# One load of the input instead of two, its cast on VectorE, and the normalisation on VectorE alone

**Trace summary.** One profiled execution on the slowest core, in us unless ns is written; L12 is line 12 of the kernel. 1 busy time (PEld: TensorE's weight loads), 2 busy tenths in 40 slices (PEclk: granted clock), 3 DMA queues, 4 the chain that ended last, 5 costly groups with the idle time before them and its releaser, 6 DMA issues.

```text
span 1123.8 us, 11188 instructions; the slowest of 8 cores (1115.8 to 1123.8 us)
## 1 busy us (share of the span) xinstructions
PE 880.3 (78%) x3914; PEld 358.8 (32%) x3914; DVE 464.3 (41%) x660; ACT 103.6 (9%) x123; POOL 94.6 (8%) x90
## 2 busy tenths in 40 slices
PE   2338107999968997505549999999999999999992
PEld 0003002333344331100003334444444444444441
DVE  1248793003331007275872334444444444444441
ACT  1221002220002220511220000000000000000000
POOL 1011381000000000000000000000000000000244
PEclk8659557999978996855559999999999999999996
DMA  6844600003040003000000030304040404040376
GB/s 133 222 96 76 122 0 1 1 14 62 1 75 1 1 8 68 0 0 1 1 0 1 1 62 13 64 12 69 7 74 2 75 1 75 1 75 1 92 244 226
DMA packets 23301, 55.60 MB, mean 49 GB/s; under 512 B 4752, under 2 KB 4752, under 8 KB 22224
## 3 DMA queue, kind: packets, MB, share of 16 engines
q0 software_dynamic: 16160, 29.68, 16.0%
q1 hardware_dynamic: 4208, 12.63, 4.0%
q10 hardware_dynamic: 2880, 12.58, 3.0%
HBM read 76.18 MB, written 8.39 MB: 75 GB/s over the span
## 4 chain that ended last, share of the span: by engine, by line
PE 64%; DVE 18%; DMA 11%; issue 3%; ACT 2%; DVEq 1%; POOL 0%; POOLq 0%; ACTq 0%
PE PS L167 64%; DMA ar<-x_fm 6%; DVE scr_b L177 6%; DMA y<-fpool 5%; DVE ar L177 5%; DVE srow L177 3%; DVE reps L177 1%; ACT bpool L184 1%; DVE qrow L177 1%; ACT qrow L184 1%; DVEq L176 1%; DVE crow L177 0%; DVE drow L177 0%; DVE bpool L177 0%; DVE fpool L177 0%
## 5 line engine op out<-in xcount | busy, mean ns | idle before, releaser
L167 PE MATMUL PS<-ar 128*128 128x512 bf16 (+1 forms) x3200 | 705.0, 378 | 21.6 <-DVE ar L177 8.4
L167 PEld LDWEIGHTS PS<-ar 128*128 128x128 bf16 x3200 | 304.0, 100 | 386.4 <-issue 56.3
L177 DVE SCALAR_TENSOR_TENSOR ar<-PS,lc,ar 128x512 bf16<-128x512 f32 x256 | 192.2, 751 | 251.0 <-PE PS L167 251.0
L177 DVE CAST ar<-PS 128x512 bf16<-128x512 f32 x96 | 66.4, 692 | 94.2 <-PE PS L167 90.6
L167 PE MATMUL PS<-ar,ones_c_b 128*1 128x512 bf16 x64 | 23.7, 509 | 56.6 <-ACT bpool L184 56.2
L198 POOL DMA_DIRECT2D ar<-we x8 | 7.0, 874 | 670.3 <-PE PS L167 670.3
L184 ACT ACTIVATE ar<-PS 128x512 bf16<-128x512 f32 x64 | 38.2, 597 | 94.5 <-PE PS L167 94.5
L191 POOL TENSOR_TENSOR fpool<-ar,fpool 128x1024 f32<-128x1024 bf16 x16 | 34.2, 2136 | 91.5 <-DVE ar L177 64.1
L177 DVE TENSOR_TENSOR ar<-fpool,ar 128x2048 bf16<-128x2048 f32 x8 | 18.3, 2292 | 56.5 <-DMA fpool<-x_fm 28.7
L167 PE MATMUL PS<-bpool,wg_sb 64*128 64x512 bf16 x32 | 18.7, 584 | 28.0 <-DVE ar L177 28.0
L167 PE MATMUL PS<-drow,ones_b 1*128 1x512 bf16 x8 | 4.4, 554 | 44.1 <-DVE crow L177 35.2
(11 more groups left out here) (111 smaller groups left out, 331.3 us busy)
## 6 DMA issues: line engine op xcount, KB each, us to landing
ar<-we POOLq DMA_DIRECT2D x8, 2048.0 KB, 15.5
fpool<-x_tm SPq DMA_DIRECT2D x16, 512.0 KB, 4.2
y<-fpool ACTq DMA_DIRECT2D x16, 512.0 KB, 4.2
ar<-x_fm POOLq DMA_DIRECT2D x8, 512.0 KB, 7.3
fpool<-x_fm ACTq DMA_DIRECT2D x4, 1024.0 KB, 7.4
fpool<-x_fm SPq DMA_DIRECT2D x4, 1024.0 KB, 8.1
ar<-wk_t POOLq DMA_DIRECT2D x1, 2048.0 KB, 15.2
ar<-wv_t POOLq DMA_DIRECT2D x1, 2048.0 KB, 14.3
```

The source lines that it names most:

```text
L167: i = eng.matmul(out, l, r, start=start, stop=stop)
L177: getattr(eng, name)(*a, **k).then_inc(S["dv"], 1)
```

**Old kernel.**

| What | Value |
|---|---|
| time, median of 2 runs | 1125.91 us (1124.85 to 1126.98) |
| the profiled execution's own time | 1125.55 us |
| its span, slowest core (all cores) | 1123.8 us (1115.8 to 1123.8) |
| granted TensorE clock of that core, mean | 0.860 of full speed |
| busy: PE / DVE / ACT / POOL | 880.3 / 464.3 / 103.6 / 94.6 us |
| chain that ended last: PE / DVE / DMA | 64% / 18% / 11% |
| first chunk's cast load issued | 3.12 us |
| last sum over features done | 78.26 us |
| first instruction of the xn stage on VectorE | 132.18 us |
| last of it on VectorE | 173.70 us |

**Computes.**

```python
xn = _layernorm(x)                       # over the 1024 features
# attention branch, on xn
qkv = xn @ w_qkv.T + b_qkv               # q: silu, k: softmax over tokens
kv  = einsum('bhnd,bhne->bhde', k, v)
out = _layernorm(q @ kv) * sigmoid((xn @ w_g1.T + b_g1) @ w_g2.T + b_g2)
attn = out @ w_out.T + b_out
# expert branch, on xn: top 2 of 8 by logits = xn @ Wr.T, capacity 769
ffn = sum over the two chosen experts of weight * (xn @ We[e])
y = x + attn + ffn
```

**Patch.** The casting DMA of every chunk is gone; VectorE casts `fbuf` to `xhi` instead, ahead of the subtraction that it had already. ScalarE and TensorE wait for that cast. The loop over the chunks now stands behind the 13 weight and constant loads of queue d2 (among them `wk` and `wv`), whose issue no longer waits for the x chunks. In the xn stage the odd blocks of 512 tokens, which GpSimd computed beside VectorE, are VectorE's as well; the arithmetic is the same.

```diff
-                for h in range(HC):
...
-                    t_xf_h.append(dma(qf, fbuf,
-                                      x_fm[128 * h:128 * (h + 1), :]))
-                    t_xbf.append(dma("d2", xhi[:, h, :],
-                                     x_fm[128 * h:128 * (h + 1), :]))
-                    w("scalar", "d2", t_xbf[h])
...
                 t_wrhi = dma("d2", wr_hi[:], wr_t.rearrange("(c p) e -> p c e", p=128))
                 dma("d2", ltri_sb[:], ltri)
...
                 t_wv = dma("d2", wkv[:, 1, :, :], wv_t.rearrange("(c p) o -> p c o", p=128))
                 dma("d2", wg1_sb[:], wg1_t.rearrange("(c p) o -> p c o", p=128))
                 t_wg = dma("d2", wg2_sb[:], wg2_t)
+
+                for h in range(HC):
+                    qf = "d1" if h % 2 == 0 else "d3"
+                    fbuf = fpool[:, :] if h % 2 == 0 else fpool2[:, :]
+                    if h >= 2:
+                        w(OWN[qf], "dv", t_xlo_h[h - 2])
+                    t_xf_h.append(dma(qf, fbuf,
+                                      x_fm[128 * h:128 * (h + 1), :]))
+                    w("vector", qf, t_xf_h[h])
+                    t_xbf.append(dve("tensor_copy", xhi[:, h, :], fbuf))
+                    w("scalar", "dv", t_xbf[h])
+                    if h >= 2:
+                        w("scalar", "pe", t_stats_h[h - 2])
+                    t_sq_h.append(act("activation", bpool2[:, h % 2, :],
+                                      xhi[:, h, :], AF.Square))
+                    t_xlo_h.append(dve("tensor_tensor", xlo3[:, h, :],
+                                       fbuf, xhi[:, h, :], ALU.subtract))
+                    if h == 0:
+                        w("tensor", "gp", t_const_gp)
+                    w("tensor", "dv", t_xbf[h])
+                    w("tensor", "ac", t_sq_h[h])
...
                 w("vector", "dv", t_reps)
-                w("gpsimd", "dv", t_reps)
                 for tb in range(TB):
                     sl = slice(512 * tb, 512 * (tb + 1))
-                    op = dve if tb % 2 == 0 else gps
-                    scr = tmpb if tb % 2 == 0 else tmpb2
                     for h in range(HC):
-                        op("tensor_tensor", scr[:, :], xhi[:, h, sl],
-                           reps[:, 0, sl], ALU.mult, inc=False)
-                        op("tensor_tensor", xn[:, h, sl], scr[:, :],
-                           reps[:, 1, sl], ALU.add, inc=(h == HC - 1))
...
+                        dve("tensor_tensor", tmpb[:, :], xhi[:, h, sl],
+                            reps[:, 0, sl], ALU.mult, inc=False)
+                        dve("tensor_tensor", xn[:, h, sl], tmpb[:, :],
+                            reps[:, 1, sl], ALU.add, inc=(h == HC - 1))
+                    t_xn_tb.append(c["dv"])
...
-                        w("tensor", t_xn_tb[tc // 4][0], t_xn_tb[tc // 4][1])
+                        w("tensor", "dv", t_xn_tb[tc // 4])
```

More of the change, by code:

```diff
@@ L260, in program @@
                 t_wg = dma("d2", wg2_sb[:], wg2_t)
+                t_xbf = []
+                t_stats_h = []
+                t_sq_h = []
+                t_xlo_h = []
+                t_xf_h = []
+                for h in range(HC):
[18 more added lines that the diff above has]
+                    w("tensor", "ac", t_sq_h[h])
+                    for tb in range(TB):
+                        mm(bank(tb)[0:1, :], ones_c_b[:, 0:1],
+                           xhi[:, h, 512 * tb:512 * (tb + 1)],
+                           start=(h == 0), stop=(h == HC - 1))
+                    for tb in range(TB):
+                        mm(bank(4 + tb)[0:1, :], ones_c_b[:, 0:1],
+                           bpool2[:, h % 2, 512 * tb:512 * (tb + 1)],
+                           start=(h == 0), stop=(h == HC - 1), inc=(tb == TB - 1))
+                    t_stats_h.append(c["pe"])
+                t_stats_pe = c["pe"]
+                t_xlo = c["dv"]
                 w("vector", "gp", t_const_gp)
@@ L343, in program @@
                 w("vector", "dv", t_reps)
-                w("gpsimd", "dv", t_reps)
                 for tb in range(TB):
                     sl = slice(512 * tb, 512 * (tb + 1))
-                    op = dve if tb % 2 == 0 else gps
-                    scr = tmpb if tb % 2 == 0 else tmpb2
                     for h in range(HC):
-                        op("tensor_tensor", scr[:, :], xhi[:, h, sl],
-                           reps[:, 0, sl], ALU.mult, inc=False)
-                        op("tensor_tensor", xn[:, h, sl], scr[:, :],
-                           reps[:, 1, sl], ALU.add, inc=(h == HC - 1))
-                    t_xn_tb.append(("dv" if tb % 2 == 0 else "gp", c["dv" if tb % 2 == 0 else "gp"]))
+                        dve("tensor_tensor", tmpb[:, :], xhi[:, h, sl],
[3 more added lines that the diff above has]
+                    t_xn_tb.append(c["dv"])
                 t_xn = c["dv"]
-                t_xn_gp = c["gp"]
                 w("gpsimd", "dv", t_xn)
```

**Forecast.** The prediction took the chain of waits in the first 174 us, where TensorE mostly waits, as the bound: 1125.9 - 5 (load stage) - 8.6 (normalisation stage) = 1112 us, range 1102 to 1121.

**Effect.** The edit saved 1.2% of the run time.

The kernel after takes 1112.59 us (median) where the kernel before takes 1125.27 us; the ratio is 0.9879, 95% interval 0.9864 to 0.9894, that is 11.9 to 15.3 us less. It is faster, by less than 2%. Two runs of after, at 1147 and 1149 us, had one die at a lower clock; they are in the median but not in the ratio, so that the ratio gives 13.6 us less and the two medians only 12.7.

The account below looks back on a forecast made before the run.

Parts of the forecast that it names:

- Size of that term: Normalisation (xn) stage: 64 VectorE instructions at 0.43 us take 33 us where 32 at 1.3 took 41.6, 8.6 us less.
- The load stage: x loads up to the last sums: f32 loads replace eight casting loads, ending at 73 to 79 us, likeliest 5 us earlier.
- The rival that was named: Load stage: weights loading beside x stretch every pair to 20 us, stage ends at about 100 us, kernel takes 1138 us.
- Behind it nothing changes: From the k projection on, behind the normalisation stage: the same matmuls, only shifted in time, no change claimed.

**Why the prediction was right.**

The forecast was 1112 us; 1112.59 us was measured, 13.6 us less than before (11.9 to 15.3).

**Main cause.** The gain comes from two places ahead of the k projection, of about equal size. The normalisation stage ran slower on two engines than on one: beside GpSimd, VectorE needs 1.2 us for a 128x512 bf16 product, alone 0.425 us. And eight casting loads, one after another on GpSimd's queue, left the chain. On the mean of the 8 cores the sums over features end 6.6 us earlier (69.9 against 76.5), and the stretch from there to the end of the normalisation is 6.6 us shorter (87.7 against 94.3). With the normalisation on VectorE alone, as the only change to the kernel before, it took 1121.6 us (ratio 0.9965, 0.995 to 0.9979); with the loads changed alone, 1120.9 us (0.9956, 0.9941 to 0.997). The two make 8.9 of the 13.6 us. Up to the end of the normalisation, though, they nearly add: in one profiled execution of each, that mark came 5.6 us earlier on the mean with the one, 6.8 with the other and 13.2 with both. What is missing lies behind it, in work that is the same in all of them and took 948.0 to 951.4 us, and in which core is the slowest; why these vary is not shown.

**GpSimd slows VectorE.** The prediction said that the two slow one another, and had it from a subtraction: the same VectorE form averages 685 ns over the whole run of before and 1205 ns in this stage, which leaves 0.43 us where GpSimd is idle. The trace of after has 425 ns. That it is GpSimd's activity and not the operands was shown by giving GpSimd 32 products on a buffer of its own during the stage: VectorE went back to 1.19 us, to 0.42 us when GpSimd stopped, and the kernel took 1136.0 us. The other direction does not hold for these products: GpSimd's took 1.15 us beside them, and as long while VectorE copied out of PSUM instead. In the kernel before both engines started an instruction every 1.29 us (GpSimd at 133.50, 134.80, 136.09, VectorE at 133.75, 135.04, 136.33): VectorE finished one for each of GpSimd's. The sum needed only VectorE's part.

The Trainium skill states in the GPSIMD Engine Reference, section "Key points", that GpSimd shares its SBUF interfaces with VectorE, with contention for VectorE instructions that have two SBUF inputs. This trace agrees: the products have two such inputs, and took 1.19 us beside GpSimd's work on other data and 0.42 us without it.

**Size of that term.** Forecast 8.6 us; measured 7.4 us on the profiled cores (41.6 us before, 34.2 after), and 6.6 us on the mean of all cores, in which a faster cast ahead of the stage is counted too. The step that was off: 64 instructions follow one another every 0.535 us ((161.74 - 127.51)/64), where 0.43 plus 0.09 was assumed; and the core whose rows were read was the one that lost most in that stage before (95.4 us from the sums to the end of the normalisation, 94.3 on the mean).

**The load stage.** Forecast: first chunk in at 16 us, three pairs of 14 to 16 us, the last chunk 8, cast, square and sums 7, the first and the last two figures without a working. That sum gives 73 to 79 us, and the 5 us that went into the forecast are its lower end; its middle would have given 2. Measured in the profiled core: 15.9, then about 12, 12 and 16 (the second chunk of each pair is taken up at 28.2, 39.8 and 56.0 us), 10.9 and 7.1 us, in all 73.95 us, 4.3 us earlier. The chain that was forecast, ScalarE issuing an odd chunk's load only behind the cast of the even one, is what the trace shows (issue at 17.53 us, cast at 16.05), and it does cost time: with every load issued as soon as its buffer was free the sums came 6.0 us earlier on the mean and the kernel took 1106.8 us. The pairs without `wk` beside them were faster than assumed and the loads with it slower, and these errors cancelled. That is luck, and so is the sum's agreement to the microsecond: the load term came out larger on the mean than forecast (6.6 against 5) and the normalisation smaller (6.6 against 8.6). Whether the load stage gained by its shorter chain of loads or by the 8.4 MB less that the core reads (67.79 against 76.18 MB) was not separated.

**The rival that was named.** Weights loading beside the chunks were to stretch every pair to 20 us. They stretched one pair, to 16 us, and the last chunk, because nine small loads stand ahead of `wk` on its queue and it starts only at 40.7 us. The cost is real all the same: with `wk` held back until the last chunk was cast, the waits for the last loads fell from 12.23 and 9.20 us to 7.56 and 4.82, and the kernel took 1105.3 us (ratio to before 0.9809, 0.9782 to 0.9836). Some 7 to 8 us that the removed loads could have given went to that.

The Trainium skill states in DMA: Bandwidth & Descriptors, section "Queues, rings and completion order", that a DMA engine takes turns between the queues that have work for it. That fits the chunk that took 9.20 us beside `wk` and 4.82 us without; how the turns were shared no run here shows.

**Behind it nothing changes.** From the end of the normalisation to the last instruction the means are 950.2 us before and 948.0 after; a second kernel with the same work on every engine as after had 950.9. The difference is within that scatter.

**What to carry to other kernels.**

Before work is split over VectorE and GpSimd, compare the time of the same VectorE form where GpSimd is idle: here two engines finished an instruction every 0.65 us (two in 1.29), one alone every 0.535. Loads that are taken off one queue come back as a chain of issues or as company for other loads; look at who issues each load, what that engine waits for first, and which big transfer is in flight with the last chunks. To move a DMA in time, give its issuing engine something to wait for; moving its line in the program may change nothing: with the weight loads moved behind the loop over the chunks `wk` was still issued at 38.97 us, with a wait added at 58.89.

**What the runs showed of the hardware.**

The slowing of VectorE by GpSimd is nearly a switch. With GpSimd at work on a buffer of its own, the 128x512 bf16 product took 1.18 to 1.19 us in each of 28 instructions, and 0.42 us in the one that began in a pause of 0.48 us between two of GpSimd's. GpSimd's own product took 1.15 us (the median of 32).

It was not only the bf16 form. Two lines of the same run, ahead of the stage, GpSimd's first seven products and VectorE's subtraction:

```profile
121.95 11.56 POOL L191 TENSOR_TENSOR bpool<-bpool 128x512 bf16<-128x512 bf16 x7 [31.42 <-DVE reps L177]
...
126.87 3.05 DVE L177 TENSOR_TENSOR bpool<-fpool,bpool 8x2048 bf16<-8x2048 f32 x1
```

The 8x2048 subtraction took 3.05 us beside GpSimd's products, and 2.28 without. Here GpSimd was held up as well: of the seven products the first three took 1.15 us each, the one during the subtraction 3.01.
